# Row-tile spills, sign ahead of mask, a fused GpSimd chain and a hand-ordered drain in a graph-attention and state-space kernel

### What is the reference?

```python
x0 = layernorm(x)
e = leaky_relu(x0 @ a[:F] + (x0 @ a[F:]).T, 0.2)
U = softmax(where(adj > 0, e, NEG_INF), axis=1)
prop_u = U @ x0
rowsum = sum(U * (0.5 * U), axis=1)
feat = soft_threshold(coe[2] * feat_odd + (1 - coe[2]) * feat_even)   # from prop_u, x0, rowsum
pu = U @ feat
x1 = x + (coe[1] * feat_even2 + (1 - coe[1]) * feat_odd2)             # from pu, feat, rowsum, h0
x2 = layernorm(x1)
z, xBC, dt = split(x2 @ W_in)
xBC = silu(conv(xBC)); dt = softplus(dt + dt_bias)
Y = chunked_scan(xBC, dt, A_log) + D * xh        # 32 chunks, the state is carried from chunk to chunk
out = x1 + rms_norm(Y * silu(z)) @ W_out @ W_lin + b_lin
```

### What does the change do?

It has four parts.

1. The codes of a group leave in four transfers of 512 KB (one for each row tile) behind the adjacency's loads 5, 8, 11 and 14, where one transfer of 2 MB stood behind load 7.
2. In ScalarE's blocks of pass 1 the sign of the next group's adjacency comes ahead of the mask.
3. The row's scalars: the operation on VectorE that made q_c goes (its part comes from the summed accumulators), ScalarE writes two elements more by an operation of their own (acc_q), GpSimd's chain is three operations shorter, and its sum of features takes two row tiles at once.
4. The five emptying slots are replaced by a drain() on each engine with an order of its own; the last chunks get their own buffers and PSUM places. Slots before that compute as before; their code is moved into functions.

```diff
-        SPILL_AT = 8
+        SPILL_AT = (5, 8, 11, 14)
...
-            def spill(G, par):
+            def spill(G, par, it):
-                dst = code_dram[bass.ds(row, IT)].rearrange("i p j -> p i j")
-                sp.dma_start(dst, code[par][:]).then_inc(S["spilled"], 16)
+                sp.dma_start(code_dram[bass.ds(row, 1)].rearrange("i p j -> (i p) j"), code[par][:, it]).then_inc(S["spilled"], 16)
...
             with nc.sync.Fori(1, NG // 2) as u:
                 for par in range(2):
-                    for h in range(SPILL_AT):
+                    for h in range(BLOCKS):
                         load_adj(u * 2 + par, h)
-                    spill(u * 2 + (par - 1), 1 - par)
-                    for h in range(SPILL_AT, BLOCKS):
-                        load_adj(u * 2 + par, h)
+                        if h in SPILL_AT:
+                            spill(u * 2 + (par - 1), 1 - par, SPILL_AT.index(h))
...
# GpSimd, features(T, k)
-                link(g.tensor_tensor(small[:, 12:14], acc_s[:, k, :, F + 1], small[:, 0:1].broadcast_to([P, 2]), ALU.mult))
+                link(g.tensor_scalar(n["qa"], acc_q[:, k, 0:1], acc_q[:, k, 1:2], n["E"], ALU.add, ALU.mult))
                 link(g.tensor_tensor(num[:], ps_sum[:, k, 0], ps_sum[:, k, 1], ALU.add))
-                link(g.tensor_tensor(small[:, 14:16], small[:, 12:14], q_c[:, k], ALU.add))
-                link(g.tensor_tensor(n["q"], small[:, 14:15], small[:, 15:16], ALU.add))
+                link(g.tensor_scalar(n["q"], num[:, F + 1:XC], n["e"], n["qa"], ALU.mult, ALU.add))
...
-                link(g.tensor_tensor(n["qz"], n["q"], n["zn"], ALU.add))
-                link(g.tensor_tensor(n["rr"], n["r"], n["r"], ALU.mult))
-                link(g.tensor_tensor(n["rho"], n["qz"], n["rr"], ALU.mult))
-                link(g.tensor_scalar(n["rho"], n["rho"], 0.5, None, ALU.mult))
+                link(g.tensor_scalar(n["rr"], n["r"], n["r"], 0.5, ALU.mult, ALU.mult))
+                link(g.tensor_scalar(n["rho"], n["q"], n["zn"], n["rr"], ALU.add, ALU.mult))
-                if not isinstance(T, int) or T >= 2:
-                    feature_sum(T - 2)
+                if k == 1 and (not isinstance(T, int) or T >= 3):
+                    feature_sum(T - 3)
...
-                link(g.tensor_tensor(featsum[:], featsum[:], xn[:, bass.ds(row, 1), :].rearrange("p a b -> p (a b)"), ALU.add))
+                link(g.tensor_tensor(featsum[:], featsum[:], xn[:, bass.ds(row, 2), :], ALU.add))
...
# VectorE, sum1(T, k)
-                v.tensor_scalar(q_c[:, k], both[:, :, F + 1], w, w, ALU.mult, ALU.mult)
                 v.scalar_tensor_tensor(out=ps_sum[:, k], in0=both, scalar=w, in1=acc_s[:, k], op0=ALU.mult, op1=ALU.add).then_inc(S["summed"], 1)
...
# ScalarE, read_acc and supertile
-                s.mul(acc_s[:, k, :, 0:cols], src, w).then_inc(S["acc_read"], 1)
+                if round_two:
+                    s.mul(acc_s[:, k, :, 0:cols], src, w).then_inc(S["acc_read"], 1)
+                else:
+                    s.mul(acc_q[:, k], src[:, :, F + 1], w)
+                    s.mul(acc_s[:, k, :, 0:F + 1], src[:, :, 0:F + 1], w).then_inc(S["acc_read"], 1)
...
+                    if not last:
+                        sign(G + 1, b)
                     if not (last and b + LEAD >= BLOCKS):
                         mask1(G, par, b + LEAD)
-                    if not last:
-                        sign(G + 1, b)
...
# the schedule, and TensorE's drain (the other engines have one each)
-            for s_ in range(NT - SLOTS, NT + STAGES):
+            for s_ in range(NT - SLOTS, NT):
                 fixed(s_)
...
+            def drain():
+                turn_xn2(LAST - 1, (LAST - 1) % 2, LAST - 3)
...
+                inputs(LAST - 1)
...
+                cumulate(LAST - 2, (LAST - 2) % 2)
+                outputs_y(LAST - 3, (LAST - 3) % 2)
+                contribution(LAST - 3)
...
+                b_times_c(LAST - 2, (LAST - 2) % 2)
+                turn_xn2(LAST, LAST % 2, 0)
+                pe.wait_ge(S["in_read"], LAST)
+                inputs(LAST)
+                turn_y(LAST - 3)
+                outputs_y(LAST - 2, (LAST - 2) % 2)
+                contribution(LAST - 2)
+                cumulate(LAST - 1, (LAST - 1) % 2)
+                b_times_c(LAST - 1, (LAST - 1) % 2)
+                outputs(LAST - 3)
...
+                turn_y(LAST - 2)
+                outputs(LAST - 2)
+                pe.wait_ge(S["xdt_ready"], LAST)
+                cumulate(LAST, LAST % 2)
+                pe.wait_ge(S["mix_ready"], LAST)
+                b_times_c(LAST, LAST % 2)
+                outputs_y(LAST - 1, (LAST - 1) % 2)
+                contribution(LAST - 1)
+                pe.wait_ge(S["out_done"], LAST - 1)
+                turn_y(LAST - 1)
+                outputs_y(LAST, LAST % 2)
+                outputs(LAST - 1)
+                pe.wait_ge(S["st_done"], LAST)
+                turn_y(LAST)
+                outputs(LAST)
...
             schedule(t_, slot)
+            drain()
```

More of the change, by code:

```diff
@@ L265, in schedule, with in_banks, in_buffers, mix_of @@
                     slot(u * SLOTS + (k + 2 * SLOTS), k, True, True, [True] * STAGES)
-            for s_ in range(NT - SLOTS, NT + STAGES):
+            for s_ in range(NT - SLOTS, NT):
                 fixed(s_)
+        LAST = NT - 1
+        spare = code0[:, 0:3].rearrange("p i j -> p (i j)").bitcast(F32)
+        zdt_last, ztan_last = spare[:, 0:DI + NH], spare[:, DI + NH:2 * DI + NH]
+        conv_last, gate_t_last = (spare[:, 1024 + i * CB * P:1024 + (i + 1) * CB * P].rearrange("p (c w) -> p c w", c=CB) for i in range(2))
+        wmix_last = spare[:, 2048:2048 + NH * P].rearrange("p (h w) -> p h w", h=NH)
+        def in_banks(c):
+            return (accA[0], accC[0]) if isinstance(c, int) and c >= NT - 2 else (ps[2], ps[3])
+        def in_buffers(c):
+            if isinstance(c, int) and c == LAST:
+                return zdt_last, ztan_last, conv_last, gate_t_last
+            return zdt, ztan, conv, gate_t
+        def mix_of(c):
+            return wmix_last if isinstance(c, int) and c == LAST else wmix
+        def x_turned(c):
+            return accC[1][:, 3 * P:4 * P] if isinstance(c, int) and c == LAST else ps[0][:, 0:P]
+        def y_turned(c):
+            if isinstance(c, int) and c >= NT - 4:
+                return (ps[1] if c == LAST else accC[1])[:, 0:DI]
+            return ps[3][:, 0:DI]
+        def g_place(c):
+            return accA[1][:, 0:P] if isinstance(c, int) and c >= NT - 3 else ps[1][:, 0:P]
+        def out_place(c):
+            if isinstance(c, int) and c >= NT - 4:
+                return (ps[1] if c == LAST else accC[1])[:, DI:DI + F]
+            return ps[1][:, P:P + F]
         XCH = 4
@@ L356, in _ @@
                 load_codes(T, T)
-            spill(NG - 1, 1)
+            for it in range(IT):
+                spill(NG - 1, 1, it)
             sp.wait_ge(S["mm_done"], R1 - NB + 1)
@@ L401, in _ @@
             schedule(nc.sync, slot)
+            for c in range(NT - 5, NT):
+                store(c, c % 2)
             sp.wait_ge(S["stored0"], 8 * NT)
@@ L487, in features @@
                 row = g.snap(T) if not isinstance(T, int) else T
-                n = {q: small[:, i:i + 1] for i, q in enumerate("E e r zn rho q qz rr s".split())}
+                n = {q: small[:, i:i + 1] for i, q in enumerate("E e r zn rho q qa rr s".split())}
                 wait(pool, "summed", T + 1)
@@ new lines, in split_dam @@
+            def split_dam(c, kc):
+                wait(pool, "dt_ready", c + 1)
+                wait(pool, "p_cum", c)
+                da = tiny[:, 2 + kc, NH:2 * NH]
+                link(g.tensor_tensor(da_parts[:, 0], tiny[:, 2 + kc, 0:NH], a_row, ALU.mult))
+                link(g.tensor_tensor(da_parts[:, 1], da, da_parts[:, 0].bitcast(F32), ALU.subtract))
+                for piece in range(4):
+                    at = slice(piece * NH // 2, (piece + 1) * NH // 2)
+                    m = g.tensor_tensor(dam.rearrange("p a h w -> p (a h) w")[:, at], upto.unsqueeze(1).broadcast_to([P, NH // 2, P]),
+                                        da_parts.rearrange("p a h -> p (a h)")[:, at].bitcast(F32).unsqueeze(2).broadcast_to([P, NH // 2, P]),
+                                        ALU.mult)
+                m.then_inc(S["dam_ready"], 1)
@@ L595, in slot @@
                 if ok[1]:
[L597 to L606, removed]
@@ L607, in slot @@
[L607 removed]
+                    split_dam(s_ - 2, k % 2)
                 if ok[3]:
[L610 to L613, removed]
+                    norm_scale(s_ - 4)
@@ L614, in slot @@
+                if isinstance(s_, int) and s_ == LAST:
+                    return
                 if ok[2]:
[L616 to L620, removed]
-                if ok[0]:
-                    wait(pool, "out_done", s_ - 4)
```

(210 more changed lines are left out.)

452 lines of the change are left out of this document (211 added, 241 removed).

### What did one profiled run look like?

One profiled execution on the slowest core, in us unless ns is written; L12 is line 12 of the kernel. 1 busy time (PEld: TensorE's weight loads), 2 busy tenths in 40 slices (PEclk: granted clock), 3 DMA queues, 4 the chain that ended last, 5 costly groups with the idle time before them and its releaser, 6 DMA issues. The chain is left out here.

```text
span 830.7 us, 21021 instructions
## 1 busy us (share of the span) xinstructions
PE 761.9 (92%) x6079; PEld 722.8 (87%) x6079; DVE 751.9 (91%) x1966; ACT 670.7 (81%) x1402; POOL 584.7 (70%) x1220
## 2 busy tenths in 40 slices
PE   3789999999999999987999999999999999999966
PEld 1489988889998889976899999999999999999854
DVE  6999999999999999886999999999999999999852
ACT  5988888888887878964888889888888988888752
POOL 5682666666666666755888778787877878788750
PEclk9879999999999999998999999999999999999975
DMA  7679797969797976231211212121111211100000
GB/s 206 202 231 308 223 315 221 314 210 335 228 311 248 293 261 226 102 69 62 67 61 44 64 44 71 39 65 63 41 63 44 66 42 62 63 17 14 8 7 7
DMA packets 97576, 110.42 MB, mean 133 GB/s; under 512 B 6481, under 2 KB 89329, under 8 KB 97521
## 3 DMA queue, kind: packets, MB, share of 16 engines
q1 hardware_dynamic: 97522, 109.78, 41.2%
HBM read 90.87 MB, written 18.89 MB: 132 GB/s over the span
## 5 line engine op out<-in xcount | busy, mean ns | idle before, releaser
L1145 ACT ACTIVATE maskA<-code 128x1024 fp32r<-128x1024 int8 x256 | 268.1, 1050 | 27.5 <-DVE code L706 26.6
L1412 PE MATMUL accA<-Y,maskA 128*128 128x260 f32 (+1 forms) x1792 | 270.9, 294 | 15.2 <-issue 5.4
L1421 PE MATMUL accC<-Y,maskC 128*128 128x260 f32 (+1 forms) x1792 | 253.7, 284 | 1.8 <-DVE maskC L714 1.8
L1412 PEld LDWEIGHTS accA<-Y,maskA 128*128 128x128 f32 x1792 | 233.2, 191 | 21.2 <-issue 13.2
L1421 PEld LDWEIGHTS accC<-Y,maskC 128*128 128x128 f32 x1792 | 229.7, 190 | 2.6 <-DVE maskC L714 2.6
L714 DVE TENSOR_SCALAR maskC<-code 128x1024 fp32r<-128x1024 int8 x256 | 214.1, 837 | 0.0
L706 DVE SCALAR_TENSOR_TENSOR code<-f_rows,neg_f,ps 128x512 int8<-128x512 int8 (+1 forms) x256 | 177.9, 736 | 4.5 <-PE ps L1353 3.5
L1082 ACT ACTIVATE edges<-adj_in 128x1024 int8<-128x1024 f32 x128 | 134.2, 1052 | 24.1 <-DMA adj_in<-in_adj_dram 24.1
L604 POOL TENSOR_TENSOR room_r<-room,room_r 128x256 fp32r<-128x256 f32 x128 | 94.2, 765 | 2.5
L976 DVE SCALAR_TENSOR_TENSOR room<-room 128x128 f32<-128x128 f32 x288 | 91.9, 340 | 0.0
L1353 PE MATMUL ps<-ident,edges 128*128 128x128 bf16 x512 | 51.6, 226 | 19.2 <-ACT edges L1082 18.4
(11 more groups left out here) (230 smaller groups left out, 1616.7 us busy)
## 6 DMA issues: line engine op xcount, KB each, us to landing
adj_in<-in_adj_dram SPq DMA_DIRECT2D x128, 512.0 KB, 4.5
edge_codes<-code SPq DMA_DIRECT2D x8, 2048.0 KB, 9.7
code<-edge_codes SPq DMA_DIRECT2D x32, 512.0 KB, 3.3
xn<-in_x_dram SPq DMA_DIRECT2D x4, 512.0 KB, 5.5
room<-in_x_dram SPq DMA_DIRECT2D x32, 64.0 KB, 1.8
room<-in_L_gnn_h_dram SPq DMA_DIRECT2D x32, 64.0 KB, 1.9
out_dram<-room SPq DMA_DIRECT2D x32, 64.0 KB, 1.6
room<-in_L_ffn_W_in_dram SPq DMA_DIRECT2D x1, 192.0 KB, 2.6
```

The source lines that it names most:

```text
L1145: s.activation(maskA[:, b % MASKS], src, ACT.Relu, bias=1.0 - LINK, scale=-1.0).then_inc(S["maskA_ready"], 1)
L1412: t_.matmul(accA[k][:, 0:2 * cols], maskA[:, b % MASKS, l * P:(l + 1) * P], y2_of(jt, 0) if cols == F else Y[:, jt, 0, :, 0:cols], start=j ...
L1421: m = t_.matmul(accC[k][:, 0:2 * cols], maskC[:, b % MASKS, l * P:(l + 1) * P], y2_of(jt, 1) if cols == F else Y[:, jt, 1, :, 0:cols], sta ...
```

### What were the times without the change?

| | before |
|---|---|
| runs (median; lowest to highest) | 833.77 us; 831.81 to 834.10 |
| the profiled execution, its own time | 832.46 us |
| its span | 830.7 us |
| mean granted TensorE clock | 0.967 |
| busy PE / DVE / ACT / POOL | 761.9 / 751.9 / 670.7 / 584.7 us |
| DMA moved | 110.42 MB, mean 133 GB/s |

### What was predicted before the run?

The prediction took VectorE to bound pass 1, TensorE pass 2 up to the last row tile, and a chain of waits the drain. Its terms, 6 + 3 + 1.5 + 8 = 18.5 us saved, gave 815 us, range 804 to 825.

### Did it help?

The kernel now needs 3.0% less time.

The changed kernel takes 808.97 us (median of four runs, 804.89 to 809.58) where the kernel before takes 833.36: 24.4 us less, a ratio of 0.970 (95% interval 0.966 to 0.973). The forecast was 815 us with a range of 804 to 825.

A forecast was written before the change was run, and what follows sets the result against it.

The forecast's parts named there:

- VectorE bounds pass 1: In pass 1 VectorE is busy 58.22 of 60 us, so only shortening its stream or its few waits is worth anything.
- The operation that made q_c, forecast at 6 us: In pass 1 this operation leaves VectorE: 0.2 us each, 30 or so of them, 6 us together.
- GpSimd's shorter chain counts only where the last row tiles of pass 1 are waited for: At the end of pass 1 only, GpSimd's shorter chain saves an estimated 1.5 us, with no profile row for it.
- The stall for the adjacency and the sign first, forecast at 3 us: In pass 1 smaller transfers and the sign ahead of the mask return 3 us; little of ScalarE's stalls reaches VectorE.
- The end of pass 1, forecast at 1.5 us: At pass 1's last row tiles, which are waited for, GpSimd's shorter chain saves an estimated 1.5 us.
- The drain, forecast at 8 us: From 790 us on, interleaved chunks bring TensorE to about 80% over 26.4 us of work: 33 us instead of 41, 8 saved.
- The other side, 840 us: In pass 1 interleaved spills make loads late, TensorE and VectorE wait, the drain gains nothing: 840 us; chance of slower 0.04.

### Why was the prediction right in direction and short in size?

**The main cause of the 24.4 us** lies in pass 1, whose last codes come 20.1 us earlier (331.1 and 311.1 us). Two things went together. VectorE's stream got shorter by 0.4 to 0.6 us in each row tile, because its small operation q_c went and because most of its masks are no longer lengthened by GpSimd; and ScalarE's stall for the adjacency no longer reaches VectorE. Neither is worth much alone. With the new row scalars but the mask first and one transfer of 2 MB, as before, the last codes come at 327.3 us, 3.8 earlier; with four transfers and the sign first but the old row scalars, at 325.1 us, 6.1 earlier; with both, 20.1. The drain gave 5.1 us more. The 815 us of the forecast was near partly because its errors had opposite signs: 10.5 us for pass 1, where some 19 came (the 24.4 less the drain's 5.1), and 8 us for the drain.

**"VectorE bounds pass 1": right.** It was busy for 58.22 of 60 us, and what left its stream shortened the row tiles. Those of 9.57 us before and 8.93 after can be summed from VectorE's instructions alone.

**The operation that made q_c, forecast at 6 us: right in size in VectorE's stream.** Its start lies 0.19 us ahead of the next instruction's, which in 28 to 32 row tiles is 5 to 6 us. It was not measured by a run of its own, and the 3.8 us above say that with the stall left in place it would not have come back in full.

**The missing term, and the step that failed: "GpSimd's shorter chain counts only where the last row tiles of pass 1 are waited for."** Nothing waited for GpSimd in the middle of pass 1, and still its chain set how long VectorE's masks took (the instruction that turns 128 x 1024 codes into 0/1 values). A mask that starts 0.05 to 0.11 us after a wide GpSimd operation (128 columns or more) takes 0.86 to 0.93 us; the same mask takes 0.68 when it starts first, and then GpSimd's operation is the one that stretches (0.42 to 0.75 us). From 80 to 310 us 45 of 94 masks were slow before (over 0.72 us) and 14 of 102 after: the first operation of the chain became 0.26 us longer, and num, the wide sum of 128 x 130 behind it, fell behind the mask. Summed over all of pass 1, what the masks took beyond 0.68 us fell from 14.2 to 6.7 us, by 7.5. The run that shows it changed nothing but GpSimd: with the fused operation split so that num started earlier again the kernel took 818.15 us against 808.97. With all the row scalars of before it took 821.8 us: 12.8 us for this part, of which q_c's 0.19 us per row tile explains less than half. That is the main cause of what the forecast missed. The forecast did not count on it, so as far as the forecast goes this gain is luck.

The Trainium skill, "SBUF — State Buffer", section "Who interferes with whom", describes this as a port pair that VectorE and GpSimd share, which the first to start holds and the other waits for; `tensor_scalar`, the mask's operation, is among those that it names as able to use the pair. For wide operations the direction agrees in these traces, with one exception below: the one that starts second is the one that stretches. It says that the pair is held for the whole instruction, and there the traces differ: a mask starting 0.24 us into a GpSimd operation of 0.96 us on one column takes 0.68 us, and one starting 0.25 us into an operation of 0.46 us takes 0.76, not the 0.89 that waiting for its end would give (the spans of GpSimd in a profile are rough).

**The stall for the adjacency and the sign first, forecast at 3 us: right in kind, too small.** I sized it by VectorE's own wait of 4.3 us over 240 us, and at the old pace that fits: four row tiles took 38.9 us before, and 38.3 with the sign first and four transfers but the old row scalars, 0.6 less. What the step left out is that the slow VectorE hid the rest of the stall. With the new row scalars and the new drain in, the kernel with both the mask first and the one transfer took 824.69 us, 15.7 us more, while the order alone cost 2.5 us (some 4 by its ratio to the kernel before) and the transfer alone 0.7. So either of the two would have done most of it, and the parts do not add up: the old row scalars alone cost 12.8 us, order and transfer together 15.7 and the old emptying slots 5.1, which makes 33.6 us, and the whole change brought 24.4. What the faster VectorE gains, a stall of ScalarE would have taken back: four row tiles took 38.3 us there and 36.1 with the whole change.

**The end of pass 1, forecast at 1.5 us from GpSimd's shorter chain: nothing came.** From the last codes to pass 2's third quarter of features it is 35.9 us before and 36.2 after. The longest row tile there grew: 9.32 us before, 10.05 after. VectorE waits three times for the feature's scalars there, before for 1.2 to 2.0 us, after for 1.7 to 2.9. With all the row scalars of before taken back the tile is 9.30 us and the waits 2.0 us at most again, so it is that part of the change; the double sum of features stands in GpSimd's chain ahead of them, which is the likely reason and was not tried. The first row tile of pass 1 was summed 1.8 us earlier, for which the forecast had no term and no run gives the reason.

**The drain, forecast at 8 us: 5.1 came.** The mechanism is right: the old slots put back alone cost 5.1 us. By the traces it depends on the execution: 49.3 us from the last mask product to the end with the old slots, twice, and 40.9 to 44.4 us in six executions with the new drain. I had TensorE at 80% over its 26.4 us of work (it was the fullest engine over those 41 us, though not from 800 to 810 us, where VectorE had 6.01 us and TensorE 5.52). After the change it got 7.60, 7.03 and 6.86 of 10 us from 770 us on, and 3.60 of the last 8, since at the end only the last chunks' own chain is left; TensorE waits 6.0 us there for the gated y of VectorE and 1.8 us for its copy by ScalarE. TensorE's clock goes with the length: the granted clock over the last 15 us is 0.50 with the old slots, 0.61 in the executions of 44.4 and 43.5 us, 0.73 in three of 41.4 to 41.7, and 0.84 in the one of 40.9. The one of 44.4 us, the changed kernel's own, has its last 8 us at the lower of the two levels (0.50). How much of the term the clock is was not separated from the order of the instructions.

**The other side, 840 us,** by loads made late by the four transfers between them: it did not occur. ScalarE's waits for the adjacency fell from 22.9 us to 1.0.

### What carries over to other kernels?

An engine that nobody waits for can still lengthen the instructions of the one that bounds the kernel: look at the spread of one instruction's duration (here 0.68 and 0.92 us for the same mask) and at what the other engine had started just before. Where the two run in step, a quarter of a microsecond in the chain of an engine that nobody waits for decided it in every row tile, so such a chain is worth placing, not only shortening. And a stall that costs little beside a slow engine has to be priced again at the faster pace: take two parts back singly and together before calling either of them useless.

### What did the runs show of the hardware?

- A VectorE mask (128 x 1024, int8 to fp32r) takes 0.68 us alone; 0.91 or 0.92 when it starts 0.05 us after a GpSimd `tensor_tensor` of 128 x 130; 0.75 to 0.77 when it starts 0.25 us after one of 128 x 128, and 0.69 at 0.39; and 1.09 when it starts 0.2 us after one of 128 x 256. Estimated from these, it is held until about 0.3 us after the start of a GpSimd operation of some 128 columns, and 0.6 us after one of 256: shorter than the operation's span in the profile (0.40 to 0.46 and 0.74 us, and such spans are rough). In one case, in the run with the split operation, a mask that started 0.05 us after a wide operation kept its 0.68 us, and the operation took 0.98 in place of 0.40.
- In the other direction, GpSimd's operation of 128 x 130 goes from 0.42 to 0.75 us when it starts 0.2 us into a mask. The fused operation on one column takes 0.45 us where its last 0.1 us falls into a mask, and 0.34 in the two cases where it ends before the mask.
- Operations of GpSimd on one column, the power of 0.96 us among them, did not lengthen a mask that started 0.06 to 0.35 us into them.
- The executions of one program spread by over 4 us (804.89 to 809.58 us), with granted clocks of 0.970 to 0.977 over the span. In the drain, where TensorE is busy for about 7 of 10 us, six executions with the same drain had granted clocks of 0.61 to 0.84 over their last 15 us.
